# Perceiver layer on one core: the attention's scores in row quarters, its own keys as 97-row products

### What is the reference?

```
x = layernorm(x)                                  # (64, 32, 128)
q, k, v = split(x @ w_qkv.T)                      # 16 heads of 8 channels
k = concat(ctx[:, :, :128], k)                    # 257 context keys, then 32 own keys
v = concat(ctx[:, :, 128:], v)
p = softmax((q / sqrt(8)) @ k.T)                  # per head, 32 queries x 289 keys
x = x + (p @ v) @ w_proj.T + b_proj
```

### Which lines change?

Eight parts, all in the attention but the last:

- **Scores by row quarters.** Queries are made for four heads of each group at once (`q_heads` holds 4 x 32 columns rather than 16 x 32), because group `gr` has its channels in partitions 32 gr to 32 gr + 31. Each of the four score products contracts over those 32 partitions only. All four are issued together, and one semaphore count stands for them. They wait for all four exponentials of the sequence before.
- **Own keys in 97-row products.** Own values lie two sequences to a tile: rows 0 to 31 own values of the even one, 32 to 63 its left-over row repeated, 64 to 95 and 96 to 127 the same of the odd one. `own_row` zeroes all rows but the 33 in use. The own probabilities are transposed straight from `probs` as 97 columns, starting 64 columns early for odd sequences, into bank 6, and the values product gets four more matmuls of 97 rows. `pack_own`, the block-diagonal values and the bank for left-over probabilities go.
- **Maxima and sums.** The maxima come as one, one and two banks.
- **Keys share the values' bank.** Key transposes take the first half of bank 7, the values' output and inverse sums the other half. Keys are transposed two sequences ahead; values are computed two sequences behind, after the key transposes.
- **Who copies what.** ScalarE takes the copy of the first probability half and copies the values' output (128 x 160) to SBUF; GpSimd normalises from there in four steps. VectorE copies the second half and the own probabilities.
- **Loads.** Keys and values load separately (512-byte rows), keys four sequences earlier. Left-over values come once, by two broadcast loads ahead of the first keys; the transpose of `k_left` waits for all three.
- **Start and end.** Own values are projected as 16 products per block with 128 columns each; eight steps are written out before the loop, and eight after (four of them past the last sequence).
- **Experts.** `NXS` is 11 rather than 15. Unused semaphores go.

The core of the diff:

```diff
             def rows_of(b, cols):
+                return ctx_dram[bass.ds(b, 1), 0:NCTX - 1, cols].rearrange("a (p c) d -> p (a c) d", c=KC)
+            def load_keys(b, u):
+                if not first(b, NSLOT):
+                    sp.wait_ge(s_keys, b - NSLOT + 1)
+                sp.dma_start(k_in[:, u, :, :], rows_of(b, slice(0, C))).then_inc(s_k_in[u], 16)
...
 tensor
-                        for k in range(2):
-                            gr = 2 * h + k
-                            last = pe.matmul(bank[S_BANK[h][k]][:, 0:KEYS],
-                                             q_heads[:, par, HG * gr:HG * gr + HG, :].rearrange("p h n -> p (h n)"),
-                                             kT[:, par, :], start=True, stop=True)
+                        else:
+                            pe.wait_ge(s_exp, 2 * b)
+                        for gr in range(G):
+                            rows = slice(N * gr, N * gr + N)
+                            last = pe.matmul(bank[S_BANK[gr]][:, 0:KEYS],
+                                             q_heads[rows, par].rearrange("p h n -> p (h n)"),
+                                             kT[rows, par, :], start=True, stop=True)
+                        last.then_inc(s_scores, 1)
+                    if exists(b - 1):
...
+                        turn_probs(b - 1, 1 - par, 1).then_inc(s_pT1, 1)
+                        turn_own(b - 1, 1 - par)
+                    if exists(b + 2):
+                        keys(b + 2, (u + 2) % NSLOT)
+                    if exists(b - 2):
+                        values(b - 2, (u + 2) % NSLOT, par)
+                    if exists(b):
+                        pe.wait_ge(s_exp, 2 * b + 1)
...
+                        turn_probs(b, par, 0).then_inc(s_pT0, 1)
...
+                def turn_own(b, par):
+                    for gr in range(G):
+                        last = pe.transpose(OWN_BANK[0:OWN_ROWS, P * gr:P * gr + P], probs_own(par, gr), ident[:])
...
 values
-                    pe.matmul(O_BANK[:, 0:P], v_own_diag[:, par], pT_own[:, par], start=True, stop=False, skip_group_check=True)
-                    pe.matmul(O_BANK[:, 0:P], v_left_diag[:, par], pT_left[:, par], start=False, stop=False, skip_group_check=True)
+                    for gr in range(G):
+                        rows = slice(N * gr, N * gr + N)
+                        pe.matmul(O_OUT[rows, :], v_now[0:OWN_ROWS, u // 2, par, rows],
+                                  pT_own[0:OWN_ROWS, par, P * gr:P * gr + P], start=False, stop=True, skip_group_check=True)
...
 scalar
+                    if exists(b + 1):
+                        keys_out(b + 1, 1 - par)
+                    if exists(b - 3):
+                        rows_out(b - 3, 1 - par)
+                    if exists(b - 1):
+                        probs_out(b - 1, 1 - par)
+                    if exists(b):
+                        for gr in range(G):
+                            if gr < 3:
+                                act.wait_ge(s_max, 3 * b + (gr + 1))
+                            if gr == 0 and not first(b, 2):
+                                act.wait_ge(s_own_T, b - 1)
+                                act.wait_ge(s_inv, b - 1)
...
 vector
+                        v.wait_ge(s_scores, b + 1)
+                        for start, end in ((0, 1), (1, 2), (2, 4)):
+                            nc.vector.tensor_reduce(neg_max[:, par, start:end], psum[:, start:end, 0:KEYS],
+                                                    AX.X, ALU.max, negate=True).then_inc(s_max, 1)
...
 gpsimd
+                    if exists(b + 1):
+                        ready_q(b + 1, 1 - par)
+                    if exists(b - 1):
+                        spread(b - 1, 1 - par)
+                    if exists(b) and par == 0:
+                        ready_v(b, u)
+                    if exists(b - 3):
+                        normalise(b - 3, 1 - par)
...
-            NXS = 15
+            NXS = 11
```

More of the change, by code:

```diff
@@ L431, in _ @@
                 ready_q(0, 0)
                 def step(b, u):
-                    if not first(b, 1):
-                        pack_own(b - 1, (u + 1) % 2)
-                    if not (isinstance(b, int) and b == B - 1):
-                        ready_q(b + 1, (u + 1) % 2)
-                    ready_v(b, u, u % 2)
-                    if not first(b, 1):
-                        spread(b - 1, (u + 1) % 2)
-                for u in range(NSLOT):
-                    step(u, u)
+                    par = u % 2
@@ L447, in _ @@
[L447 removed]
+                with pool.Fori(PEELED, B // NSLOT - 1) as turn:
                     for u in range(NSLOT):
                         step(turn * NSLOT + u, u)
[L450 to L453 removed]
+                for b in range(B - NSLOT, B + LAST):
+                    step(b, b % NSLOT)
             @block.scalar
@@ L526, in _ @@
                     pe.matmul(bank[3][:], w_T[:, 1, :], ln_T[:, cols], start=True, stop=True).then_inc(s_proj, 1)
-                    if n:
-                        pe.wait_ge(s_v_own, n)
-                    for k in range(SPB):
-                        for gr in range(G):
-                            rows = slice(N * gr, N * gr + N)
-                            last = pe.matmul(bank[4][rows, N * k:N * k + C // G], ln_T[:, BLK * n + N * k:BLK * n + N * k + N],
-                                             w_T[:, 2, rows], start=True, stop=True, skip_group_check=True)
@@ L546, in keys @@
+                def keys(b, u):
+                    pe.wait_ge(s_k_in[u], loaded(b, u))
+                    if not first(b, 1):
+                        pe.wait_ge(s_keys_out, b)
+                    if not first(b, 5):
+                        pe.wait_ge(s_o_rows, b - 4)
+                    for c in range(KC):
+                        last = pe.transpose(KEY_OUT[:, P * c:P * c + P], k_in[:, u, c, :], ident[:])
                     last.then_inc(s_keys, 1)
                 def turn_probs(b, par, h):
-                    pe.wait_ge(s_exp, 2 * b + (h + 1))
@@ L550, in turn_probs @@
-                    if not first(b, 1):
-                        pe.wait_ge(s_pT_out, 2 * b + (h - 1))
                     for k in range(2):
```

386 lines of the change are left out of this document (196 added, 190 removed).

### Where does the old version spend its time?

The page is one execution under the profiler, slowest core; times in us unless marked ns, Lnnn a source line. Parts: engine busy times, 40 slices in busy tenths (PEclk is TensorE's granted clock), DMA queues, the critical chain, the costliest instruction groups (busy, mean ns, idle before and its releaser), DMA issues. The chain is left out here.

```text
span 754.2 us, 14892 instructions
## 1 busy us (share of the span) xinstructions
PE 622.8 (83%) x4426; PEld 428.6 (57%) x4426; DVE 465.4 (62%) x919; ACT 316.8 (42%) x1003; POOL 399.6 (53%) x685
## 2 busy tenths in 40 slices
PE   3899999999999999997487888889528464777993
PEld 2577777777777777775122222223216254766993
DVE  6077777777777777776628487696654912343446
ACT  3555555655555665552223151504015322343550
POOL 3155555555555555551535849373526666666540
PEclk9999999999999999999559998999956767998997
DMA  5014452121111112110000000000001011111216
GB/s 161 3 44 134 133 133 60 52 56 56 56 56 53 48 54 56 56 42 2 1 0 0 0 1 0 0 1 0 1 0 56 0 29 45 44 40 43 39 37 171
DMA packets 30472, 33.26 MB, mean 44 GB/s; under 512 B 3498, under 2 KB 20996, under 8 KB 30436
## 3 DMA queue, kind: packets, MB, share of 16 engines
q1 hardware_dynamic: 27940, 27.68, 13.0%
q0 software_dynamic: 2496, 5.12, 2.5%
HBM read 28.13 MB, written 4.65 MB: 43 GB/s over the span
## 5 line engine op out<-in xcount | busy, mean ns | idle before, releaser
L594 PE MATMUL psum<-kT,q_heads 128*128 128x289 f32 x512 | 145.9, 408 | 0.8 <-ACT kT L482 0.8
L639 DVE COPY pT<-psum 128x512 f32<-128x512 f32 x128 | 86.5, 676 | 73.3 <-PE psum L554 73.3
L499 ACT ACTIVATE probs<-psum,neg_max 128x289 f32<-128x289 f32 x256 | 126.1, 497 | 12.7 <-DVE inv_sum L672 2.3
L659 DVE TENSOR_REDUCE neg_max<-psum 128x2 f32<-128x578 f32 x128 | 96.7, 755 | 21.8 <-PE psum L594 19.8
L427 POOL TENSOR_TENSOR probs_own<-probs,ones 128x128 f32<-128x128 f32 x64 | 25.8, 404 | 134.9 <-ACT probs L499 134.9
L594 PEld LDWEIGHTS psum<-kT,q_heads 128*128 128x128 f32 x512 | 87.3, 190 | 16.1 <-issue 1.0
L554 PE MATMUL psum<-ident,probs 128*128 128x128 f32 x512 | 79.0, 277 | 0.9 <-ACT probs L499 0.8
L554 PEld LDWEIGHTS psum<-ident,probs 128*128 128x128 f32 x512 | 64.3, 152 | 11.3 <-ACT probs L499 1.6
L395 POOL TENSOR_TENSOR q_heads<-qT,head_scaled 128x512 f32<-128x512 f32 x64 | 67.2, 1050 | 6.1 <-ACT k_own L469 6.1
L479 ACT COPY pT_own<-psum 128x128 f32<-128x128 f32 x64 | 17.0, 266 | 119.6 <-PE psum L545 119.6
L836 POOL TENSOR_TENSOR read<-recep,state 128x496 f32<-128x496 f32 x32 | 44.7, 1397 | 39.6 <-DVE state L1058 39.6
(11 more groups left out here) (257 smaller groups left out, 1320.0 us busy)
## 6 DMA issues: line engine op xcount, KB each, us to landing
kv_in<-in_ctx SPq DMA_DIRECT2D x64, 256.0 KB
w_gate<-in_L_ffn_Wg SPq DMA_DIRECT2D x1, 1408.0 KB, 7.5
w_up<-in_L_ffn_Wu SPq DMA_DIRECT2D x1, 1408.0 KB, 6.7
x_res<-in_x SPq DMA_DIRECT2D x4, 256.0 KB, 3.7
v_left_in<-in_ctx SPq DMA_DIRECT2D x64, 2.0 KB
w_down<-in_L_ffn_Wd SPq DMA_DIRECT2D x2, 512.0 KB, 5.2
x_rows<-x_cen SPq DMA_DIRECT2D x4, 256.0 KB, 2.3
w_gate<-y_rows SPq DMA_DIRECT2D x4, 256.0 KB, 3.7
```

Source lines behind the costliest of these rows:

```text
L499: last = nc.scalar.activation(probs[:, par, gr, :], bank[S_BANK[h][k]][:, 0:KEYS], ACT.Exp, bias=neg_max[:, par, gr:gr + 1], accum_out=row ...
L594: last = pe.matmul(bank[S_BANK[h][k]][:, 0:KEYS], q_heads[:, par, HG * gr:HG * gr + HG, :].rearrange("p h n -> p (h n)"), kT[:, par, :], s ...
L639: nc.vector.tensor_copy(pT[:, par, h, :], bank[PT_BANK[h]][:]).then_inc(s_pT_out, 1)
L659: nc.vector.tensor_reduce(neg_max[:, par, 2 * h:2 * h + 2], psum[:, 2 * h:2 * h + 2, 0:KEYS], AX.X, ALU.max, negate=True).then_inc(s_max, 1)
```

### How long did it take before?

| | |
|---|---|
| median of three runs | 750.01 us |
| profiled execution | 755.94 us |
| its span, first to last instruction | 754.2 us |
| TensorE busy in the span | 622.8 us (83%) |
| VectorE, ScalarE, GpSimd busy | 465.4, 316.8, 399.6 us |
| mean granted TensorE clock, as a share of 2.4 GHz | 0.912 |
| DMA moved | 33.26 MB |

### What did the forecast say?

TensorE's order of work in the attention loop was taken as the bound: 63 steps of 3.65 us, 230.0 for 307.6, give -77.6; start +2 and end -0.4 make -76, so median 750.01 becomes 674 us, range 660 to 702.

### Faster or slower?

The kernel now needs 10.5% less time.

The changed kernel took 672.06 us (median of four runs, 671.7 to 674.21) against 750.86 for the kernel before, run beside it on the same chip (four runs, 749.54 to 755.18): a ratio of 0.895, 95% interval 0.891 to 0.899. The forecast was 674, its range 660 to 702.

The account below looks back on a forecast made before the run.

Parts of the forecast that it names:

- TensorE's step: Attention loop: TensorE's time per sequence falls from 4.90 to 3.65 us, 1.25 less, over 63 steps.
- Rival 3: Attention scores: quarters don't run abreast at all; step 5.12, time 767 us, slower than before; chance 0.05.
- rival 1: Attention scores: row quarters overlap only in part; 705 us at half abreast, 683 by the skill's 0.64; chance 0.15.
- a change of division: TensorE in the loop: each switch of the array's division costs 0.23 us; four per sequence, 0.92.
- The other chain: Attention loop: scores wait for the previous sequence's exponentials; this loop takes 3.48, with two more semaphores 3.5 to 3.7 us.
- near tie: Attention loop: TensorE's sum at 3.65 us and the loop through the exponentials at 3.5 to 3.7 are nearly equal.
- Rival 2: Attention loop: evacuation chain longer than TensorE's sum, by slips between ScalarE's copies and first exponential; 690 us; chance 0.09.
- Transfers: Attention loop: 512 packets per sequence take 0.9 of every 3.65 us and cost nothing.
- rival 4: Attention loop: the granted clock falls to its lower level; at half clock step 7.3, time 900 us; chance 0.04.
- The start: Before the loop: TensorE waits for two broadcast transfers of 3.5 us; +2 us, ends 0 and +5.
- The end: After the last scores, up to the projection: 8.9 us in place of 9.3, so -0.4.
- The stage behind it: After the projection: gather slots fall from 15 to 11; 0 us, ends -5 and +3.

Follow-up runs that it names:

- experiment 1: The changed kernel with each score product contracting over all 128 rows again, the rest kept; 762.39 us, ratio 1.013 to the kernel before.
- experiment 7: The kernel before with row quarters two abreast, plus three extra whole-array products per sequence; 812.46 us.
- experiment 10: The changed kernel with broadcast loads behind the first keys, value products right behind the scores, two ScalarE semaphores passed ahead of the first maximum; 667.72 us, ratio 0.885.
- experiment 4: The changed kernel without two of the four transposes of own probabilities; 666.27 us, mean step 3.51.
- experiments 4 to 6: The changed kernel without two own transposes (666.27 us), with the first maximum over 144 of 289 keys (672.98), and with both cuts (655.63).
- experiment 9: The kernel before with 11 gather slots in place of 15 and nothing else; 751.79 us, ratio 0.998.
- experiments 3 and 10: The first: the changed kernel with two broadcast loads behind four key loads, TensorE not waiting for them; 666.53 us. The second has its own line (experiment 10).
- experiment 2: The kernel before with row quarters alone, in the old order, so two score products abreast; 969.52 us, ratio 1.288.

### Why was the prediction right?

**The bound and the mechanism.** TensorE's step was to fall from 4.90 to 3.65; it fell to 3.55, and experiment 1 shows that without the row quarters nothing of it is left. Rival 3 falls with the 7 ns between the score records, and rival 1 with the price of a quarter: two abreast took 0.69 from scores to transposes at full clock (152.68 - 151.99 in experiment 7), four abreast take 0.69 too (183.91 - 183.22), so the second pair of quarters was free. Against the 1.96 of before, 0.69 is 2.8 times less, with a change of division in it. The Trainium skill, "TensorE: Matmul & The Clock Gate", Part 3, has 3.07 times for four row quarters, from which rival 1's 0.64 came; the runs cannot part its missing overlap from a change of division, but they do not pay both: 0.64 and the 0.23 of a change would be 0.87. The single records lean to the change. An fp32 product is two records, and the 0.69 is 0.35 from first to second records and 0.35 from there to the transposes, where a record on the whole array took 0.245 before. The same tenth too much stands behind the first record of the three whole-array products in experiment 7, right after another division (0.21 to the second record, then 0.11 each).

**The terms of the step.** The transposes hold their price (0.43 to L604 for four, 0.108 each). Streaming is 0.49 + 1.54 + 0.65 + 0.05 = 2.73, as worked out; the other 0.82 of the step, spread over four changes of division, is 0.21 each where 0.23 was taken. That is the 0.1 of difference, 6 us over the loop.

**The other chain.** It was given 3.5 to 3.7 and came to 3.55: from exponentials' end to start 0.05 as said, scores to maximum 0.83 for 0.88, maximum to first exponential 0.63 for 0.48 to 0.68, exponentials 2.04 for 2.08. The two semaphores took 0.13 of this (experiment 10). By itself the chain is some 3.51 (experiment 4), so TensorE's sum sets the step by 0.04. The near tie was right (experiments 4 to 6). The Trainium skill, "TensorEngine Tiling (Array Packing)", PSUM Bottleneck, says that the copies out of PSUM may become the bound; here the chain that comes next is of maxima and exponentials, which read PSUM too, and it stops the next cut (experiments 4 and 10), but not this one. Rival 2 did not come true: ScalarE's last copy ends at 184.05 (183.44 + 0.61), when the first maximum only starts.

**Transfers** cost nothing in the loop: no wait on one stands among those from 60 to 260 us, nor among those from 39.8 to 100 us, which hold the first sixteen sequences.

**The clock** (rival 4) held 1.00 but for 41.9 to 48.7 us, where two steps took 4.46 and 3.99 in place of 3.55, some 1.4 us in all that no term of the sum held. The chance given to it was not idle: in the loop of before with its scores two abreast it came true, at 1.29 times the time before.

**The start** is the term that was mis-sized: +6.1 for +2, beyond its upper end of 5. The step behind it took the two broadcast loads at the 3.5 us of their packets by the earlier trace rows and had them finish in line. In the profile after they took 8.3 us from issue to landing:

```profile
v_own<-in_ctx SPq DMA_DIRECT2D x2, 512.0 KB, 8.3
```

SP's loads behind them moved in the same stretch: between 3 and 16 us one queue carried 6431 packets, among them four key loads that took 6.2 us (median) to land. And the instruction that waited was the one ahead of all layer-norm transposes. The price of the packets was a floor for the wait, not its length.

**The end** was +0.02 for -0.4: eight transposes and two further rounds of values wait for VectorE and ScalarE between 266 and 272 us (0.26 and 0.38), which the forecast had too short; which of its terms was too small is not shown. The stage behind it was 7.8 shorter with the same instructions. The prediction had put 5.9 of that down to the profiled execution of before, and experiment 9 agrees: the kernel before ran from 749.09 to 760.04 over seventeen runs, and eleven slots alone change nothing. The granted clock of that stage was 0.84 in the execution of before, 0.85 after the change and 0.86 in experiment 9. What is left, 1.9, can't be told from the spread of the stage: experiments 3 and 10 took 399.1 and 400.2 for it with the changed kernel's instructions.

So the forecast is right to 2 us by two misses that nearly cancel: the loop 5 better, start and end 4.5 worse, and 1.9 better in the last stage. That closeness is luck; the step, 3.55 where 3.65 was worked out term by term, is not.

### What carries over to other kernels?

Price a step on TensorE by the starts of its instructions, and price a change of the array's division as an instruction of its own: 0.21 us four times was nearly a quarter of the new step. Before row quarters are taken, look at what else the loop gives the array: four abreast paid at once, two abreast alone cost 29% through the clock. And a wait for a broadcast load belongs as far from the first matmul as its data allows: moving one such wait was worth 5.5 us of 672.

### What did the runs show of the hardware?

That TensorE busy 510 of 512 us can stand at a granted clock of 0.50 throughout was not expected; after three more whole-array products per sequence the same loop ran at 1.00, and after eight more transposes per sequence the changed one stayed at 1.00. Why the clock fell in the first steps of some executions (41.9 to 48.7 us after the change) and not in others (the kernel before, experiments 4 and 6) stays open.

At 0.50 experiment 2's step was 8.36 where the same work at 1.00 takes 4.77 by experiment 7: 1.75 times, not twice. Two transposes took 0.43 there and 0.22 here, twice as long; a pair of scores with its change of division 1.26 and 0.69, 1.83 times; and the 0.15 for ScalarE stands in the step at full clock alone. So what does not follow the clock lies in that wait and around the changes of division; the runs do not part it further.
